# One-hot destination rows built on ScalarE by absolute value and rectifier

## What was changed

The one-hot of a batch, 128 x 4 x 128 values, was made by VectorE's comparison of a row of column numbers with the destination rows, which VectorE first copied out of the record. Now ScalarE makes it as relu(1 - |column number - row|): it negates the rows three batches ahead, takes the absolute values two batches ahead, lane by lane, and applies the rectifier one batch ahead. TensorE waits for the rectifier's semaphore, the record loads wait for the negation, and VectorE's wait for the stored node rows stands before the clearing of the sums in place of after it.

```diff
         raw = [carve_g([LANE * REC]) for _ in range(RING)]
         parts = [w.bitcast(BF16).rearrange("p (j w) -> p j w", w=PARTS) for w in raw]
         attr_of = [carve_g([LANE, 4]) for _ in range(RING)]
-        row_of = [carve_g([LANE]) for _ in range(RING)]
+        minus_row = [carve_g([LANE]) for _ in range(RING)]
+        row_off = [carve_g([LANE, P]) for _ in range(2)]
         col_of = [carve_g([LANE], I32) for _ in range(RING)]
         feat = [carve_g([LANE, NODE]) for _ in range(RING)]
         r_t = [carve_g([LANE, 3 * V]) for _ in range(RING)]
...
         s_order = sem("order_chain")
         s_ordered = sem("order_products")
         s_rho = sem("outer_products_ready")
+        s_row = sem("rows_negated")
+        s_roff = sem("rows_taken_off")
+        s_row_hot = sem("rows_compared")
         s_blk = sem("block_staged")
         s_t = sem("block_turned")
         s_tt = sem("turned_block_copied")
...
                 if not first:
                     sp.wait_ge(s_merged, q - RING + 1)
+                    sp.wait_ge(s_row, q - RING + 1)
                 sp.dma_start(raw[r].rearrange("p (h f) -> p h f", h=2),
                              batch_records[ds(q, 1)].rearrange("q p h f -> (q p) h f")).then_inc(s_rec[r], 16)
...
                                         scale=attr_of[r][:, j, 3:4])
                 last.then_inc(s_xd, 1)
-            def four_batches(i):
+            def negate_rows(q, r, at):
+                act.wait_ge(s_rec[r], at)
+                a.activation(minus_row[r], parts[r][:, :, 0], ACT.Copy, scale=-1.0).then_inc(s_row, 1)
+
+            def take_rows_off(q, r, first=False):
+                act.wait_ge(s_row, q + 1)
+                if not first:
+
+                    act.wait_ge(s_row_hot, q - 1)
+                for j in range(LANE):
+                    last = a.activation(row_off[r % 2][:, j, :], iota1[:, :], ACT.Abs, bias=minus_row[r][:, j:j + 1])
+                last.then_inc(s_roff, 1)
+
+            def compare_rows(q, r, first=False):
+                act.wait_ge(s_roff, q + 1)
+                if not first:
+
+                    act.wait_ge(s_grp, 2 * q - 2 * RING + 2)
+                a.activation(hot[r], row_off[r % 2], ACT.Relu, bias=1.0, scale=-1.0).then_inc(s_row_hot, 1)
+
+            def rows_ahead(q, r, at, first=False, ends=0):
+                if ends < 3:
+                    compare_rows(q + 1, (r + 1) % RING, first)
+                if ends < 2:
+                    take_rows_off(q + 2, (r + 2) % RING)
+                if ends < 1:
+                    negate_rows(q + 3, (r + 3) % RING, at)
+
+            def four_batches(i, first=False):
                 for r in range(RING):
                     times_dist(i * RING + r, r, i * 16 * LANE + 16 * LANE)
-
-            with act.Fori(0, PLAIN // RING // 2) as i:
+                    rows_ahead(i * RING + r, r, i * 16 + (16 if r == 0 else 32), first and r < RING - 1)
+
+            for r in range(3):
+                negate_rows(r, r, 16)
+            take_rows_off(0, 0, first=True)
+            take_rows_off(1, 1, first=True)
+            compare_rows(0, 0, first=True)
+            four_batches(0, first=True)
+            with act.Fori(1, PLAIN // RING // 2) as i:
                 four_batches(i)
             act.wait_ge(s_wload, 16 * WLOADS)
...
                 if s == 7 and front:
                     copy_a0(t, p, started < 2)
-            def eight_slots(t, p, **parts):
+            def eight_slots(t, p, ends=False, **parts):
                 for s in range(PER_BLOCK):
                     q = PLAIN + t * PER_BLOCK + s
-                    times_dist(q, s % RING, (PLAIN // RING + t * 2 + s // RING) * 16 * LANE + 16 * LANE)
+                    at = PLAIN // RING + t * 2 + s // RING
+                    times_dist(q, s % RING, at * 16 * LANE + 16 * LANE)
+                    rows_ahead(q, s % RING, at * 16 + (16 if s % RING == 0 else 32), ends=max(0, s - PER_BLOCK + 4) if ends else 0)
                     slot(t, p, s, **parts)
             a.activation(std, ident[:, 0:1], ACT.Sqrt)
...
             eight_slots(1, 1, tail=False, started=1)
             eight_slots(2, 0, started=2)
             eight_slots(3, 1)
-            with act.Fori(2, (NB - 1) // 2) as i:
+            with act.Fori(2, (NB - 1) // 2 - 1) as i:
                 for p in range(2):
                     eight_slots(i * 2 + p, p)
+            eight_slots(NB - 3, 0)
+            eight_slots(NB - 2, 1, ends=True)
             for s in range(PER_BLOCK):
                 slot(NB - 1, 0, s)
             for s in range(PER_BLOCK):
...
             four_chunks(CHUNKS // SLOTS4 - 1, last=True)
             dve.wait_ge(s_sorted, CHUNKS)
+            dve.wait_ge(s_node, 16 * NB)
             v.memset(sums[:, :, :], 0.0).then_inc(s_sums0, 1)
             dve.wait_ge(s_sums0, 1)
             v.engine_nop().then_inc(s_added, 2 * RING)
             for k in range(SLOTS4):
                 dve.wait_ge(s_scattered[k], 16 * (CHUNKS // SLOTS4))
-            dve.wait_ge(s_node, 16 * NB)
             v.memset(w_lin, 0.0).then_inc(s_w, 1)
...
                     dve.wait_ge(s_rho, q - RING + 1)
                 dve.wait_ge(s_rec[r], at)
                 v.tensor_reduce(attr_of[r], parts[r][:, :, ATTR_AT:PARTS].rearrange("p j (a n) -> p j a n", n=3), AX_X, ALU.add)
-                v.tensor_copy(row_of[r], parts[r][:, :, 0])
                 with nc.allow_low_precision(reason="whole numbers"):
                     v.tensor_reduce(col_of[r], parts[r][:, :, COL_AT:COL_AT + 2], AX_X, ALU.add).then_inc(s_merged, 1)
...
                 if not first:
                     dve.wait_ge(s_grp, 2 * q - 2 * RING + 2)
                 v.tensor_tensor(r_t[r].rearrange("p j (i w) -> p j i w", i=3), spread(f[:, :, T_AT:T_AT + V], 2, 3),
-                                spread(attr_of[r][:, :, 0:3], 3, V), ALU.mult)
-                v.tensor_tensor(hot[r], spread(iota1[:, :], 1, LANE), spread(row_of[r], 2, P), ALU.is_equal).then_inc(s_rho, 1)
+                                spread(attr_of[r][:, :, 0:3], 3, V), ALU.mult).then_inc(s_rho, 1)
                 if add:
                     add_group(q - 2, r, 1)
                 dve.wait_ge(s_vp, q + 1)
...
             def sum_batch(q, r):
                 pe.wait_ge(s_xr, q + 1)
                 pe.wait_ge(s_xd, q + 1)
+                pe.wait_ge(s_row_hot, q + 1)
                 pe.wait_ge(s_added, 2 * q - 4 + 2 * RING)
                 for h in range(2):
```

## What the kernel has to compute

```python
xj = node_features[col]                              # source row of each edge
s, v = xj[:, :64], xj[:, 64:].reshape(e, 32, 3)
m0 = s @ Wm_ss * dist * INV8 + einsum('eui,ei->eu', v, r_vec) @ Wm_vv * c0 + s @ Lm_s * INV8
m1 = (s @ Wm_sv)[:, :, None] * r_vec[:, None, :] * INV8 \
     + einsum('eui,uw->ewi', v, Wm_vs) * dist * c1 + einsum('eui,uw->ewi', v, Lm_v) * c1
agg = segment_sum(concat([m0, m1]), row)             # sum over the edges of each destination row
...                                                  # per node: bilinear products of x with agg
x = layernorm(x + node_features + upd)
```

## The kernel as it stood

| what | value |
|---|---|
| time, median of 3 runs | 3716.21 us (3708.18 to 3723.03) |
| profiled execution's own time | 3724.59 us |
| its span | 3722.8 us |
| VectorE (DVE) busy | 3403.0 us (91%) |
| TensorE (PE) busy | 3095.6 us (83%) |
| GpSimd (POOL) busy | 2449.3 us (66%) |
| ScalarE (ACT) busy | 2150.0 us (58%) |
| granted TensorE clock, mean | 0.92 |

### Profiler output for the unedited kernel

How to read it: one execution, slowest core, us unless ns; L and a number is a source line. 1 busy time by engine, 2 the same in 40 slices (tenths; PEclk the granted TensorE clock), 3 DMA queues, 4 the chain that set the end, 5 groups by cost and what they waited for, 6 DMA issues and landing times.

```text
span 3722.8 us, 83283 instructions
## 1 busy us (share of the span) xinstructions
PE 3095.6 (83%) x18620; PEld 2409.9 (65%) x18620; DVE 3403.0 (91%) x7488; ACT 2150.0 (58%) x7984; POOL 2449.3 (66%) x2242
## 2 busy tenths in 40 slices
PE   5699976767756779998888998899999888999887
PEld 4477743333336667777777777777777777777764
DVE  7688999999965559999999999999999999999988
ACT  4245569999962335555555555555555555555554
POOL 3011147777766777777777777777777777777760
PEclk9977877787778999999999999999999999999998
DMA  3011111111136666666565566656666555655671
GB/s 139 7 44 47 47 38 47 45 47 47 47 114 172 180 176 165 161 160 158 153 161 157 158 157 159 160 155 161 157 159 160 159 159 155 160 157 155 159 140 26
DMA packets 272714, 466.08 MB, mean 125 GB/s; under 512 B 156777, under 2 KB 181821, under 8 KB 272317
## 3 DMA queue, kind: packets, MB, share of 16 engines
q0 software_dynamic: 122496, 419.30, 41.5%
q1 hardware_dynamic: 149949, 44.44, 5.2%
HBM read 414.61 MB, written 48.97 MB: 125 GB/s over the span
## 4 chain that ended last, share of the span: by engine, by line
DVE 28%; issue 27%; PE 27%; DVEq 9%; POOL 6%; DMA 2%; SPq 1%; POOLq 1%; ACT 0%; ACTq 0%
DVEq L1129 6%; PE psum L1475 5%; PE psum L1476 4%; DVE space L1133 4%; DVE space L1195 3%; POOL edge_table L604 3%; DVE space L1208 3%; POOL space L617 3%; PE psum L1478 3%; DVE space L1139 3%; DVE space L1180 2%; DVE space L1151 2%; PE psum L1385 2%; PE psum L1512 2%; DVE space L910 2%
## 5 line engine op out<-in xcount | busy, mean ns | idle before, releaser
L617 POOL DMA_INDIRECT space<-node_table,space x1712 | 1919.2, 1121 | 635.9 <-issue 430.9
L815 ACT ACTIVATE space<-psum,space 128x64 f32<-128x64 f32 x3136 | 706.6, 388 | 965.3 <-PE psum L1512 898.5
L1475 PE MATMUL psum<-space 128*128 128x192 f32 x3424 | 932.1, 355 | 334.5 <-DVE space L1151 334.2
L1475 PEld LDWEIGHTS psum<-space 128*128 128x128 f32 x3424 | 537.8, 197 | 441.1 <-DVE space L1133 359.6
L1476 PE MATMUL psum<-space 128*128 128x160 f32 x3424 | 766.0, 306 | 0.0
L750 ACT ACTIVATE space<-space 128x160 f32<-128x160 f32 x1712 | 602.3, 451 | 272.9 <-DMA space<-node_table,space 230.2
L1478 PE MATMUL psum<-space 128*128 128x96 f32 x3424 | 626.8, 266 | 0.0
L1476 PEld LDWEIGHTS psum<-space 128*128 128x128 f32 x3424 | 625.5, 196 | 0.0
L1478 PEld LDWEIGHTS psum<-space 128*128 128x128 f32 x3424 | 576.9, 196 | 0.0
L604 POOL DMA_INDIRECT edge_table<-xall x404 | 437.4, 1083 | 144.8 <-issue 125.2
L1512 PE MATMUL psum<-space 128*128 128x512 f32 x784 | 410.0, 606 | 0.0
(11 more groups left out here) (241 smaller groups left out, 4946.7 us busy)
## 6 DMA issues: line engine op xcount, KB each, us to landing
space<-node_table,space POOLq DMA_INDIRECT x1712
node_table<-space SPq DMA_DIRECT2D x48, 224.0 KB
edge_table<-space SPq DMA_DIRECT2D x8, 888.0 KB, 19.9
space<-edge_table SPq DMA_DIRECT2D x428, 16.0 KB
edge_table<-xall POOLq DMA_INDIRECT x404, 2.4
space<-in_x_dram SPq DMA_DIRECT2D x49, 80.0 KB, 1.8
xall<-in_x_dram SPq DMA_DIRECT2D x1, 3840.0 KB
out_dram<-space SPq DMA_DIRECT2D x49, 66.2 KB
```

Source lines behind the costliest of these rows:

```text
L617: g.indirect_dma_start(out=feat[r][:, j, :], out_offset=None, in_=nodes, in_offset=bass.IndirectOffsetOnAxis(ap=col_of[r][:, j:j + 1].bitc ...
L815: last = a.activation(prod_ss[h][:, :, n2 * (BANK // S) + k], psum[:, n % SRING, k * S:(k + 1) * S], ACT.Copy, scale=agg0[p][:, at:at + 1])
L1475: t.matmul(to, hot[r][:, j, :], feat[r][:, j, 0:SUMS], start=(n == 0), stop=False, skip_group_check=True)
```

## A guess before measuring

VectorE was taken to set the block stage's pace, then GpSimd's gathers at 5.5 us a batch, with 5.6 likelier through coupling; 384 batches times 0.37 us gave about 140 us off, 3575 us, range 3490 to 3680.

## On the chip

The kernel now needs 4.6% less time.

| what | before | after |
|---|---|---|
| time, median of 4 runs each, same chip | 3719.62 us | 3548.03 us |
| ratio, with 95% interval | | 0.9535 (0.9504 to 0.9567) |
| profiled execution's own time / span | 3724.59 / 3722.8 us | 3534.0 / 3532.2 us |
| VectorE busy, whole span | 3403.0 us | 3133.7 us |
| ScalarE busy, whole span | 2150.0 us | 2889.1 us |

The kernel is 171.6 us faster. The profiled spans differ by 190.6 us, because in the traced execution of after the sort ahead of the batches ended earlier: the first gather starts at 1072.6 us in place of 1093.5 (in the traces of the experiments, with the same sort, at 1082.0 to 1095.8). From the first gather's start to the last one's it is 2546.5 us before and 2377.1 us after, 169.4 us less, close to the timed difference.

The account below looks back on a forecast made before the run.

Parts of the forecast that it names:

- That the opening gains nothing: Opening stage: VectorE is busy only 51.6 of 90 us, so taking work from it there buys nothing.
- What leaves VectorE: Block stage, per batch: comparison 683 ns and row copy 158 ns leave VectorE; 6.0 us becomes about 5.16.
- What stops the gain: Block stage: GpSimd's four gathers with issue time, 5.5 us a batch, end the gain at best; coupled engines make 5.6 likelier.
- ScalarE's new work: Block stage: four absolute values, a rectifier and a negation add about 2.0 us a batch to ScalarE's 3.36, 5.4 in all.
- The sum: Whole kernel: 384 batches times 0.37 us, about 140 us off, giving 3575 us.
- The way to slower: Block stage: full ScalarE delays distance scaling or products, or reloads tables per block; 6.3 us a batch, 3830 us; slower 0.08.

## Afterwards

### Why the prediction was right, and which of its terms were off

The main cause, shown: VectorE's instructions set the pace of the 384 batches that run with a block's update beside them, and the change took some of them away. Before, VectorE was busy 5.97 of each 6.00 us; after, a batch takes 5.52 us. With the comparison and the copy put back on VectorE beside ScalarE's new work, into tiles nobody reads and with the comparison behind everything TensorE waits for in a batch, the kernel took 3725.19 us in one run, as before. Where the one-hot is built, and how early, is worth nothing by itself; that VectorE does not spend the time is worth it all.

**That the opening gains nothing** was right. The first 44 batches wait for gathers: 70 gathers in 90 us before and after, although VectorE's busy time there fell from 51.6 to 41.6 us. With three gathers in place of four that stage's batch fell from 5.18 to 3.96 us (starts of the gathers, batch 4 to batch 40).

**What leaves VectorE**, forecast as 683 + 158 = 841 ns a batch, was mis-sized: it is the sum of two mean durations, and durations on this engine overlap. The timeline of VectorE in the kernel before (start, duration in us) shows it:

```profile
2503.71 0.68 DVE L1147 TENSOR_TENSOR space<-iota,space 128x512 f32<-128x512 f32 x1
2504.32 0.35 DVE L1133 TENSOR_TENSOR space<-space,psum 128x192 f32 x1
...
2505.15 0.16 DVE L1123 CAST space<-space 128x4 f32<-128x4 bf16 x1
2505.22 0.15 DVE L1125 TENSOR_REDUCE space<-space 128x4 int32<-128x8 bf16 x1
```

The comparison (L1147) starts 0.61 us before the next instruction, though it lasts 0.68, and the copy (L1123) 0.07 us before the next, though it lasts 0.16. The Trainium skill says so too ("Perfetto Trace Analysis", section "Optimizing Scalar/DVE Operations"): part of a profiled instruction's latency overlaps with the next instruction. The trace agrees, with 0.07 us of the comparison and 0.09 us of the copy. What goes is the distance from start to start, 0.68 us in this batch and 0.67 on the mean of 166 batches, not 0.84. With both put back, VectorE's busy time went from 5.34 to 6.00 us a batch, 0.66 us. From 5.97 the 0.67 leaves 5.30 us; 5.34 was measured, and in place of falling to the forecast 5.16 us VectorE stayed a limit.

**What stops the gain**, forecast as GpSimd's gathers at 5.5 us a batch, was half right. The gathers did become a limit, but at 5.34 us: their mean fell from 1140 to 1066 ns between 1500 and 3300 us. And they share the limit with VectorE, at 5.34 us too. With three gathers in place of four the batch took 5.38 us; with a VectorE reduction over half its input, 5.42 us; with both, 5.21 us. There TensorE no longer waits: it is the engine that the prediction left out of its account, 5.28 us a batch busy in the changed kernel and a limit at 5.21 us once the other two are lighter. The one that it named beside the gathers, ScalarE, held nothing. Of the 0.67 us taken from VectorE, 0.48 us reached the batch; some 0.04 us went into VectorE's other instructions becoming longer (the merge's first reduction, for one, from 190 to 199 ns). The other 0.15 us is VectorE's idle time, which rose from 0.03 to 0.18 us a batch. Of the 59.2 us of it in the 1800 us window, the profile puts 10.2 to TensorE and 7.3 to the gathers' data, and shows no cause for 40.0.

**ScalarE's new work**, forecast at 2.0 us a batch, is 1.72 us of busy time (3.36 to 5.08). By lines it is more, 422.5 + 214.2 + 74.1 us over 325 batches or 2.19 us, as these overlap as well. The forecast's own terms, four times 0.34, 0.6 and 0.15, add up to 2.1; the last, for the negation, stood on no row of such an instruction, and its mean is 228 ns. The work cost the time nothing that could be measured: with 1.35 of the 1.72 us cut, the kernel took 3536.82 us, a ratio to before of 0.9509 (0.9479 to 0.9538) beside 0.9535 (0.9504 to 0.9567). It filled time in which ScalarE had waited for TensorE's products.

**The sum**, 5.6 us a batch and 140 us off, came near partly by luck, because two errors leaned against each other: the gathers were shorter than forecast (5.34 for 5.5 us), and less left VectorE than forecast, so that it stood level with them and a batch took 0.18 us more than either, where 0.1 had been forecast. 5.52 us came, and 171.6 us off. The sum also took 0.37 us a batch where 6.00 less 5.6 is 0.40, which would have been 154 us. And a gain of 0.48 us in each of 384 batches would be 184 us: by the starts of the gathers, the batches from 100 to 400 gained 0.47 us each, but the 56 ahead of them in that stage 0.41 and the last 27 only 0.22.

**The way to slower**, ScalarE holding up TensorE or reloading a table at each block's square root, did not happen: ScalarE's wait for TensorE's products shrank to 118.2 us in 1800 us, and both traces hold two table loads in all, 1.3 us each. Its price took a wait of 0.9 us a batch to remain; before, that wait was 865.1 us over 350 batches, or 2.5 us a batch.

Left open: why the gathers became shorter, and what lies behind most of the 0.18 us between the 5.34 us of either engine and the batch's 5.52 us.

### What to carry to other kernels

Price an instruction that leaves a busy engine by the distance from its start to the next one's, where the next one does not wait, and not by its mean duration; for the short copy here they were 0.07 and 0.16 us. Before counting on the whole of it, write down what each other engine needs for the same unit of work, issue time included: here the gain ended where GpSimd's gathers and the relieved engine stood level, and lightening either one alone then gave 0.14 or 0.10 us where both gave 0.31. An engine that is idle for much of the time can take such work at little cost: ScalarE, idle for 44%, took 1.7 us a batch, and cutting 1.35 us of it again gained nothing clear of the noise. Here its results were made a batch ahead of their use; no run tried it without that lead.

### What the runs showed of the hardware

How long a gather keeps GpSimd goes with how busy VectorE is. The median is 946 to 949 ns in every kernel here, yet the mean in the block stage is 1140 ns before the change, 1066 ns after it, 1096 ns with the comparison and the copy put back on VectorE, and 1098 ns with three gathers in place of four. The gathers' line of the kernel before, 1500 to 3300 us:

```profile
L617 POOL DMA_INDIRECT space<-node_table,space x1200 | 1368.2, 1140 | 434.2 <-issue 291.6 <-DVE space L1125 120.7 <-PE psum L1478 21.9
```

The same with the comparison and the copy put back:

```profile
L624 POOL DMA_INDIRECT space<-node_table,space x1193 | 1307.9, 1096 | 492.7 <-issue 314.5 <-DVE space L1171 142.7 <-PE psum L1525 35.5
```

And with three gathers in place of four:

```profile
L622 POOL DMA_INDIRECT space<-node_table,space x1004 | 1102.8, 1098 | 698.4 <-PE psum L1521 283.9 <-issue 228.3 <-DVE space L1168 186.2
```

So some gathers are much longer than the median, and they weigh less when VectorE is less busy: its busy share was 99.6% before, 96.7% after, 99.4% with its work put back and 98.9% with three gathers, and with a reduction halved it was 92.3% and the gathers' mean 1050 ns. The Trainium skill ("SBUF — State Buffer", section "Who interferes with whom") has VectorE and GpSimd share a port pair, for which a VectorE instruction with two SBUF inputs, such as the comparison, contends with GpSimd's reads. The fall from 1140 to 1066 ns fits that, but the comparison is not what all of it hangs on: the kernel with three gathers has no comparison and shows 1098 ns, and halving a reduction, which has one input, shortened the gathers too. No run here separates the kinds of instruction.

TensorE's granted clock in the block stage, as a share of the higher of its two levels, 2.4 GHz, went from 0.98 to 1.00 with the shorter batch, with TensorE busy 96% of the time in place of 90%. With VectorE's work put back it was 0.97, with TensorE busy 91%.
